# A pooled, blurred and attended audio tower with two-of-eight experts: the order of all engines' steps rewritten

**Profile.** The page is one execution under the profiler, slowest core; times in us unless marked ns, Lnnn a source line. Parts: engine busy times, 40 slices in busy tenths (PEclk is TensorE's granted clock), DMA queues, the critical chain, the costliest instruction groups (busy, mean ns, idle before and its releaser), DMA issues. The chain is left out here.

```text
span 203.6 us, 2544 instructions
## 1 busy us (share of the span) xinstructions
PE 155.3 (76%) x692; PEld 88.5 (43%) x692; DVE 119.7 (59%) x521; ACT 90.7 (45%) x166; POOL 57.0 (28%) x67
## 2 busy tenths in 40 slices
PE   3929895987949895986989198959939964996162
PEld 1508574464527543643744155437415523432011
DVE  3352576779342995597569559933981794291231
ACT  0121261158193848376584527485583740261000
POOL 8544210110110242144207212420440152043061
PEclk9995899797896998899999669999996995896855
DMA  3799600000027004500820190046009203704601
GB/s 95 194 210 213 90 2 3 0 0 0 2 68 144 2 0 126 109 0 6 189 45 0 53 187 0 0 120 118 0 6 194 38 0 89 146 3 96 139 2 26
DMA packets 14905, 13.82 MB, mean 68 GB/s; under 512 B 6251, under 2 KB 10603, under 8 KB 14891
## 3 DMA queue, kind: packets, MB, share of 16 engines
q1 hardware_dynamic: 13275, 12.72, 28.6%
q0 software_dynamic: 528, 0.80, 2.5%
q10 hardware_dynamic: 1088, 0.13, 0.5%
HBM read 12.47 MB, written 1.18 MB: 67 GB/s over the span
## 5 line engine op out<-in xcount | busy, mean ns | idle before, releaser
L334 ACT ACTIVATE g_sb<-hidden,b_f 128x512 f32<-128x512 f32 x64 | 40.6, 684 | 23.6 <-PE hidden L625 23.5
L634 PE MATMUL expert<-g_sb,w_sb 128*64 128x512 f32 x128 | 40.5, 722 | 4.1 <-DVE yw L445 4.1
L624 PE MATMUL hidden<-x2t,w_hi 128*128 128x512 f32 x64 | 30.5, 476 | 3.9 <-ACT g_sb L334 3.9
L445 DVE SCALAR_TENSOR_TENSOR yw<-expert,b_sb,w_bc 128x512 f32<-128x512 f32 x32 | 23.7, 743 | 12.6 <-DMA w_bc<-w_dram 7.4
L290 POOL TENSOR_TENSOR y<-yw 128x512 f32<-128x512 f32 x8 | 10.2, 1279 | 64.0 <-DVE yw L445 64.0
L625 PE MATMUL hidden<-x2t,w_lo 128*128 128x512 f32 x64 | 26.4, 412 | 0.0
L743 PE MATMUL mixed<-ident,y_sum 128*128 128x128 f32 x32 | 6.9, 352 | 22.9 <-POOL y_sum L302 22.9
L276 POOL TENSOR_TENSOR rstd<-ve,minus_half 128x4 f32<-128x4 f32 x8 | 8.1, 1017 | 39.4 <-DVE ve L430 39.4
L624 PEld LDWEIGHTS hidden<-x2t,w_hi 128*128 128x128 f32 x64 | 12.9, 201 | 13.3 <-issue 11.5
L743 PEld LDWEIGHTS mixed<-ident,y_sum 128*128 128x128 f32 x32 | 4.3, 172 | 27.6 <-POOL y_sum L302 27.6
L541 DVE TENSOR_SCALAR xh<-h_all,mom,rstd 128x64 f32<-128x64 f32 x32 | 13.9, 494 | 2.2 <-POOL rstd L293 1.9
(11 more groups left out here) (118 smaller groups left out, 266.5 us busy)
## 6 DMA issues: line engine op xcount, KB each, us to landing
w_bc<-w_dram SPq DMA_DIRECT2D x16, 512.0 KB, 5.9
x_sb<-in_x SPq DMA_DIRECT2D x3, 672.0 KB, 9.7
out<-h_all SPq DMA_DIRECT2D x8, 128.0 KB, 4.7
w_sb<-in_L_ffn_W POOLq DMA_DIRECT2D x3, 256.0 KB, 8.0
x_sb<-in_x SPq DMA_DIRECT2D x2, 336.0 KB, 3.9
x_sb<-in_x SPq DMA_DIRECT2D x3, 90.0 KB, 11.3
w_dram<-w_t SPq DMA_DIRECT2D x8, 16.0 KB, 1.4
x_sb<-in_x SPq DMA_DIRECT2D x2, 45.0 KB, 4.4
```

What stands on the lines that cost most here:

```text
L334: nc.scalar.activation(g_sb[r % 2][e][:], hidden[e % 2][:], ACT.Gelu, bias=b1_f[:, e:e + 1]).then_inc(g_ready, 1)
L445: V.scalar_tensor_tensor(out=yw[q][:], in0=expert[q % 2][:], scalar=b2_sb[:, q:q + 1], in1=w_bc[d % 2][:, q], op0=ALU.add, op1=ALU.mult).t ...
L624: MM(hidden[e % 2][:], w1_hi[:, e], x2t[r % 2][:], start=True, stop=False)
L634: last = MM(expert[q % 2][half * C:(half + 1) * C], w2_sb[:, 2 * q + half], g_sb[d % 2][2 * q + half][:], start=True, stop=True)
```

**Timings so far.**

| | before |
|---|---|
| time, median of 3 runs | 205.56 us (204.84 to 205.67) |
| profiled execution | 205.44 us, span 203.6 us |
| TensorE busy, 692 matmuls | 155.3 us (76%) |
| VectorE busy | 119.7 us (59%) |
| ScalarE busy | 90.7 us (45%) |
| GpSimd busy | 57.0 us (28%) |
| mean granted TensorE clock | 0.871 of full speed |
| first closing starts | 78.6 us |
| VectorE, one tensor_tensor over 128x256 (the addition to o_part) | 0.424 us |

**Reference program.**

```python
def tower(x):
    h = max_pool(conv3(max_pool(x, 2, stride=1), blur_kernel), 2, stride=2)   # 32 x 128 x 64
    # causal attention, one head of 64, over 128 positions
    a = layernorm(h)
    Q, K, V = a @ Wq + bq, a @ Wk + bk, a @ Wv + bv
    h = h + softmax(causal(Q @ K.T / 8)) @ V
    # mixture of experts, 2 of 8, hidden width 128
    a = layernorm(h)
    xn = (a - mean(a)) * rsqrt(var(a) + eps) * gamma + beta
    logits = xn @ Wr + br
    w_full = scatter(softmax(top_2(logits)))                                  # zero for 6 of 8
    y = sum(w_full[e] * (gelu(xn @ W1[e] + b1[e]) @ W2[e] + b2[e]) for e in range(8))
    return h + y
```

**Change tried.** Four things change together.

1. Each engine's step has a new order: the routing of tile r comes first, and the closing of a tile is done in the next step (o = k - 4) in the middle of TensorE's list. The transposes of tile t for the experts (turn_x2) move from the start of the next step to the end of this one.
2. The broadcast of w is four loads, one for each pair of experts, each with a semaphore of its own, where it was two loads with one semaphore.
3. The layernorms' means are no longer subtracted from the activations. The weights wq, wk, wv, w1 and wr are instead multiplied by the centring matrix (identity less 1/64) by TensorE, once. The scaling by the reciprocal spread is then one tensor_tensor for a tile in place of four tensor_scalar. Weights are loaded once and not once for each half of the partitions.
4. The first three steps are written out by hand in an order of their own, in all engines.

The diff, cut to its core. The removed lines of the steps are those of the listing above and are left out. First the w broadcast, the centred weights and the scaling:

```diff
         w_spilled = [sem(f"w_spilled{i}") for i in range(2)]
-        w_spread = [sem(f"w_spread{i}") for i in range(2)]
...
+                sp.wait_ge(w_spilled[i], 16 * (r // 2 + 1))
+                for q in range(PAIRS):
+                    sp.dma_start(
+                        w_bc[i][:, q],
+                        w_dram[i].rearrange("(p h t) -> p h t", h=2, t=N)[q].unsqueeze(1).to_broadcast([2, C, N]),
+                    ).then_inc(w_spread[i][q], 16)
...
+            V.tensor_tensor(centre[:].rearrange("p (s c) -> p s c", s=2), centre[:].rearrange("p (s c) -> p s c", s=2),
+                            ident[0:C, 0:C].unsqueeze(1).to_broadcast([C, 2, C]), ALU.add).then_inc(centre_ready, 1)
...
+            dve.wait_ge(attn_w_centred, 1)
+            for half in (slice(0, C), slice(C, P)):
+                last = V.tensor_copy(wqkv[half, :, half], mixed[half, 0:3 * C].rearrange("p (w c) -> p w c", w=3))
+            last.then_inc(attn_w_ready, 1)
...
+            def take_w1(half):
+                act.wait_ge(w1_centred, half + 1)
+                nc.scalar.activation(w1_hi[:, 4 * half:4 * half + 4].rearrange("p e h -> p (e h)"), hidden[half][:],
+                                     ACT.Copy).then_inc(w1_hi_ready, 1)
...
-            def normalise_1(n):
+            def scale_1(n):
                 dve.wait_ge(rstd1_ready, n + 1)
                 if n >= 1:
                     dve.wait_ge(x1_turned, n)
-                for j in range(J):
-                    last = V.tensor_scalar(xh1[:, j % 2, j // 2], h_all[:, J * n + j], mom1[:, j, 0:1], rstd1[:, j:j + 1],
-                                           ALU.subtract, ALU.mult)
-                last.then_inc(xh1_ready, 1)
+                V.tensor_tensor(xh1[:], batches(h_all, n).rearrange("p (s i) c -> p i s c", s=2),
+                                rstd1[:].rearrange("p (s i) -> p i s", s=2).unsqueeze(3).to_broadcast([P, 2, 2, C]),
+                                ALU.mult).then_inc(xh1_ready, 1)
...
+            def scale_2(t):
+                dve.wait_ge(rstd2_ready, t + 1)
+                V.tensor_tensor(xh2[:], batches(h2_all, t), rstd2[:].unsqueeze(2).to_broadcast([P, J, C]),
+                                ALU.mult).then_inc(xh2_ready, 1)
...
+            def take_w1_rest(half):
+                dve.wait_ge(w1_hi_ready, half + 1)
+                V.tensor_tensor(w1_lo[:, 4 * half:4 * half + 4].rearrange("p e h -> p (e h)"), hidden[half][:],
+                                w1_hi[:, 4 * half:4 * half + 4].rearrange("p e h -> p (e h)").bitcast(F32),
+                                ALU.subtract).then_inc(ffn_w_ready, 1)
...
+            pe.wait_ge(attn_in, 16 * ATTN_LOADS)
+            pe.wait_ge(centre_ready, 1)
+            MM(mixed[:, 0:3 * C], centre[:], attn_w[:].rearrange("p w c -> p (w c)"), start=True, stop=True).then_inc(attn_w_centred, 1)
...
+            for half in range(2):
+                MM(hidden[half][:], centre_g[:], w1_sb[:, 4 * half:4 * half + 4].rearrange("p e h -> p (e h)"),
+                   start=True, stop=True).then_inc(w1_centred, 1)
```

TensorE's step, with the helpers whose place or waits changed (the other helpers wrap the same instructions as before):

```diff
             def step(k):
+                p, t, r, d, o = k, k - 1, k - 2, k - 3, k - 4
                 if live(d):
                     down(d, 0)
+                if live(r):
+                    logits(r)
                     up(r, 0)
                     up(r, 1)
                 if live(p):
+                    turn_x1(p)
                 if live(d):
                     down(d, 1)
                 if live(t):
+                    turn_probs(t)
+                if live(o):
+                    close(o)
+                if live(p):
+                    project(p)
+                if live(r):
+                    turn_w(r)
+                if live(t):
+                    attend(t)
                 if live(d):
                     down(d, 2)
+                if live(r):
+                    up(r, 2)
                 if live(p):
+                    score(p)
+                if live(r):
+                    up(r, 3)
                     up(r, 4)
                 if live(d):
                     down(d, 3)
                 if live(r):
+                    up(r, 5)
+                if live(r):
                     up(r, 6)
                     up(r, 7)
...
             pe.wait_ge(consts, 5)
...
+            def close(o):
+                pe.wait_ge(sum_step, 3 * o + 3)
+                if live(o + 2):
+                    pe.wait_ge(lg_ready, o + 3)
+                for j in range(J):
+                    last = nc.tensor.transpose(mixed[:, j * T:(j + 1) * T], y_sum[:, j * T:(j + 1) * T], ident[:])
+                last.then_inc(closed, 1)
...
+            def turn_x2(t):
+                pe.wait_ge(split2_ready, t + 1)
+                pe.wait_ge(probs_t_ready, t + 1)
+                if t >= 1:
+                    pe.wait_ge(w_t_ready, t)
+                for j in range(J):
+                    last = nc.tensor.transpose(turned[:, j * T:(j + 1) * T], split2[:, j].rearrange("p s c -> p (s c)"), ident[:])
+                last.then_inc(x2_turned, 1)
...
+            def attend(t):
+                pe.wait_ge(probs_t_ready, t + 1)
+                pe.wait_ge(v_ready, t + 1)
+                if t == 1:
+                    pe.wait_ge(wr_ready, 1)
+                if t >= 1:
+                    pe.wait_ge(lg_ready, t)
+                if t >= 4:
+                    pe.wait_ge(o_ready, t - 3)
+                for j in range(J):
+                    last = MM(mixed[:, j * T:j * T + C + 1], probs_t[:, j], v_sb[t % 2][:, j], start=True, stop=True)
+                last.then_inc(attn_done, 1)
```

ScalarE's step, the weighting, and VectorE's step:

```diff
             def step(k):
                 p, t, r = k, k - 1, k - 2
+                if live(r):
+                    take_x2(r)
                 if live(t):
+                    exps(t)
                 if live(p):
+                    take_x1(p)
+                if live(r):
+                    share_gap(r)
                 if live(t):
+                    take_probs(t)
                 if live(r):
                     gelu(r, 0)
                     gelu(r, 1)
+                if live(p):
+                    take_qk(p)
+                if live(r):
                     for e in range(2, E):
                         gelu(r, e)
...
             def combine(d, q):
                 dve.wait_ge(expert_done, PAIRS * d + q + 1)
-                if q == 0:
-                    dve.wait_ge(w_spread[d % 2], 32 * (d // 2 + 1))
+                dve.wait_ge(w_spread[d % 2][q], 16 * (d // 2 + 1))
+                if d >= 1:
+                    dve.wait_ge(sum_step, 3 * (d - 1) + (1, 1, 2, 3)[q])
+                if d == 0 and q == 0:
+                    dve.wait_ge(ffn_main_in, 16 * FFN_MAIN_LOADS)
                 V.scalar_tensor_tensor(out=yw[q][:], in0=expert[q % 2][:], scalar=b2_sb[:, q:q + 1],
                                        in1=w_bc[d % 2][:, q], op0=ALU.add, op1=ALU.mult).then_inc(yw_ready, 1)
...
             def step(k):
                 p, t, r, d, o = k, k - 1, k - 2, k - 3, k - 4
+                if live(p + 1):
                     moments_1(p + 1)
                 if live(d):
                     combine(d, 0)
                 if live(r):
+                    rank(r)
+                if live(p + 1):
+                    scale_1(p + 1)
+                if live(r):
+                    choose(r)
                 if live(d):
                     combine(d, 1)
+                if live(o):
+                    finish(o)
+                if live(r):
+                    weigh(r)
+                if live(p):
+                    take_v(p)
+                if live(r):
+                    take_w(r)
                 if live(t):
+                    residual(t)
+                    moments_2(t)
                 if live(d):
                     combine(d, 2)
+                if live(p):
+                    greatest(p)
                 if live(t):
+                    scale_2(t)
                 if live(d):
                     combine(d, 3)
```

The fill, on TensorE; the other engines have lists that match it:

```diff
+            pe.wait_ge(attn_in, 16 * ATTN_LOADS)
+            pe.wait_ge(centre_ready, 1)
+            MM(mixed[:, 0:3 * C], centre[:], attn_w[:].rearrange("p w c -> p (w c)"), start=True, stop=True).then_inc(attn_w_centred, 1)
+            blur_even(0)
+            blur_odd(0)
+            blur_even(1)
+            turn_x1(0)
+            blur_odd(1)
+            project(0)
+            score(0)
+            pe.wait_ge(w1_in, 16)
+            pe.wait_ge(centre_ready, 2)
+            for half in range(2):
+                MM(hidden[half][:], centre_g[:], w1_sb[:, 4 * half:4 * half + 4].rearrange("p e h -> p (e h)"),
+                   start=True, stop=True).then_inc(w1_centred, 1)
+            turn_x1(1)
+            turn_probs(0)
+            attend(0)
+            project(1)
+            pe.wait_ge(row_ready, 1)
+            pe.wait_ge(h2_ready, 1)
+            for e in range(E):
+                MM(mixed[:, e:e + 1], w1_sb[:, e], beta_sb[:], start=True, stop=True)
```

(268 more changed lines are left out.)

410 lines of the change are left out of this document (145 added, 265 removed).

**Estimate beforehand.** TensorE was taken to bound the kernel at 19.1 us a step; gains of 33 us at best (closing 20, clock 6, w 3, fill 4) less 5 us taken back, from 205.6 us, gave about 178 us, range 168 to 190 us.

**Outcome.** The changed kernel takes 245.64 us (median of 4 runs, 243.49 to 246.85), the kernel before 205.62 us (median of 4, 204.84 to 207.08). The ratio is 1.193, with a 95% interval of 1.180 to 1.205: slower by 19%, where 178 us were forecast. Some executions of one and the same kernel are over 1.5% longer than its fastest; the ratios here leave them out, the medians do not.

What follows compares the result with a forecast made beforehand.

Steps and rivals of the forecast that it cites:

- The w broadcast starts earlier: Spreading w over the partitions: an earlier start removes VectorE's 7.4 us of waiting, of which some 3 us shortens the run.
- TensorE sets the pace: Middle of the run: TensorE bounds each tile step, which lasts 19.1 us before the change.
- its largest wait: TensorE ahead of the closing transposes: idle 4.39 us until GpSimd sums the last expert pair, 22.9 us over eight closings.
- A step of some 16 us: Whole kernel: each tile step falls from 19.1 to some 16 us, and the time from 205.6 to about 178 us.
- the fill: Start of the kernel: the first steps written may give 4 us more.
- The closing's 20 us: Closing moved a step later in TensorE's list: seven of eight give back most of 22.9 us, about 20 us.
- 6 us for the clock: TensorE behind the idle time at a closing: perhaps 1 us a step of slow clock regained, about 6 us.
- 3 for w: VectorE's wait for the w broadcast: only the part in the last two steps adds to the gain, some 3 us.
- 5 taken back: Chain from logits to transposes inside a step gets tighter: new waits of 0.6 to 0.8 us a step, 5 us lost.
- The scaling in one operation: VectorE's layernorm scaling: one operation instead of four turns 21.8 us into sixteen of about 0.42 us, saving 15 us, mostly hidden.
- The strongest way to the other side: ScalarE, held for the tanh and gelus, delays attention over 3.5 us a step: 208 us; chance of any slowdown over 0.5%: 0.05.

**Why the prediction was wrong.**

The main cause is the form of the new loads that spread the expert weights w over the partitions. Each of them has 2 as its outermost dimension (64 copies of each of two rows) and keeps only as much as two of the 16 DMA engines busy: the share is 0.13, the rate 50 GB/s, and a pair of 256 KB takes 5.2 us. Each of the eight tiles spreads 1 MB, which takes 20.9 us. The store of the next w is in only when these loads are, and only then the next loads are issued; that loop is 23.9 us, longer than the 19.1 us step that it was to shorten. With each of these loads alone cut into two with 64 copies outermost (the wide loads), the changed kernel took 176.28 us instead of 245.64. With the narrow loads and their waits by pair alone put into the kernel before, that one took 259.52 us instead of some 205.

- *"The w broadcast starts earlier, which removes VectorE's 7.4 us of waiting for it."* This is the step that failed. It counted the earlier start of the loads and put their new form at nothing. In the profile before, a load of 512 KB landed 5.9 us after its issue and the DMA share stood near 1.0; the change had rewritten the loads' form, and the wait became 81.5 us. With 64 copies outermost, two loads to a pair, the profile lists no such wait.
- *"TensorE sets the pace", and its largest wait is for the sum before the closing (the transposes of the summed experts).* The first half did not hold for the changed kernel, where the transfers set the pace. The second half was right, and hidden by the failed step. With the wide loads TensorE's wait for the sum, 22.9 us over eight closings before, was 2.7 us, at the last tile, and its mean granted clock rose from 0.871 to 0.954. In the changed kernel itself the closing waited 12.9 us for VectorE's logits, which stood behind the weighting that waited for w, and 9.7 us for the last sum; the clock was 0.50 behind such idle time, from 102 to 112 us for one (0.50 of full speed is the 1.2 GHz level).
- *A step of some 16 us and 178 us in all.* With the wide loads the step is 15.5 us on average (18.9 before) and the time 176.28 us. The span's gain of 29.3 us (203.6 to 174.3) divides as follows, by the start of the transposes of tiles 1 and 7 for the experts: 2.7 us up to the first of them (57.98 to 55.26; 4 were forecast for the fill), 20.5 us in the six steps between (113.5 to 93.0), 6.1 us behind the last. The part of the fill is not firm: in the changed kernel's own profile the same transposes start at 52.64 us, which would make it 5.3. The closing's 20 us came as forecast (22.9 to 2.7). The 6 us for the clock, 3 for w and 5 taken back have no run of their own, nor have the new order, the centred weights and the fill, so that 178 lies near 176.28 does not prove each term.
- *The scaling in one operation saves VectorE 15 us.* Mis-sized: with the wide loads 21.8 us became 12.9, a saving of 8.9. The first scaling takes 0.425 us, as assumed, but the second takes 1.19 us on average (see the last section). What this costs in time is not shown; the forecast itself had called most of it hidden.
- *The strongest way to the other side: ScalarE, held for the tanh, delays attention, and the time is 208 us.* It was the wrong rival. In the same order with wide loads ScalarE's tanh waited 4.6 us in all for its input (2.7 us before the change); in the changed kernel it was 27.4 us, because the ranking came late behind the starved weighting.

The Trainium skill, "DMA: Bandwidth & Descriptors", section "Rules for kernel authors", advises to put a dimension that is a multiple of 16 outermost, and says that an outermost dimension of fewer than 16 confines a transfer to at most as many engines. The three forms run here agree: 2, 4 and 64 outermost gave shares of 0.13, 0.26 and, in the bursts, 0.58 to 1.06.

Once two engines are assumed for such a load, which no row of the trace before shows, the size could have been bounded from that trace. In its bursts all 16 engines moved 213 to 244 GB/s, so two at the same rate each would move 27 to 31 GB/s, and the 1 MB of a tile would take 34 to 39 us (an estimate from those rows), against a step of 19.1 us. It took 20.9 us, since the two moved 50 GB/s, but either number forbids a step of 16 us.

**What to carry to other kernels.**

When a diff rewrites a transfer's access pattern, its old duration is void, even with the same bytes from the same place: read the outermost dimension of both sides, and look at the DMA share in a window where nothing else is in flight, since a flat share of 2/16 or 4/16 gives the cause away. When a transfer is split for finer waits, look at the form of each part, and ask whether anything waits for the parts: here two large loads with one semaphore were as fast as eight small ones, and four narrow ones cost 69 us. A loop from store to load to the next store turns a transfer longer than the step into the length of the step, however early it is issued. And one execution's total can hide a loss: a run with 4 copies outermost was as fast as one with 64, though its drain was 4.2 us longer.

**What the hardware showed that was not expected.**

What one DMA engine moves depends on how many are at work. At a share of 0.13 (two engines) the loads moved 50 GB/s and at 0.26 (four) 102, some 25 GB/s each, while all 16 together moved 213 to 244, 13 to 15 each. In all three cases the loads copied rows of 2 KB from w_dram. What limits the 16 is not shown.

The second scaling is a tensor_tensor of 128x256 from SBUF to SBUF. It took 0.41 to 0.43 us where GpSimd was not adding, and 0.51 to 1.50 us where it started beside GpSimd's addition of 128x512. In every such case of the two profiles looked at here it ended 0.27 to 0.29 us behind the end of that addition, as if it stood until the addition was done. That is a reading of the timelines; no run took the two apart on purpose. Timeline of the kernel with wide loads by pair, where the addition ends at 99.68 and the scaling at 99.97:

```profile
98.41 1.27 POOL L327 TENSOR_TENSOR y<-y,yw 128x512 f32<-128x512 f32 x1
98.55 1.42 DVE L547 TENSOR_TENSOR xh<-h_all,rstd 128x256 f32<-128x256 f32 x1
```

In the changed kernel, where the scaling started 0.99 us behind the addition and not 0.14, it took 0.58 us and ended at 90.57, 0.28 us behind the addition's 90.29:

```profile
89.00 1.29 POOL L326 TENSOR_TENSOR y<-y,yw 128x512 f32<-128x512 f32 x1
...
89.99 0.58 DVE L546 TENSOR_TENSOR xh<-h_all,rstd 128x256 f32<-128x256 f32 x1
```
